# Layer 2 to layer 3 of a mixture of experts: where each unit is weighed, and in which form stored units enter layer 3

### What is the reference?

```python
w = softmax(mean(x, axis=0) @ Wr + br)              # route weight of each expert
h = relu(bn1(einsum('bfd,edh->bfeh', x, W1) + b1))  # layer 1
h = relu(bn2(einsum('bfeh,ehk->bfek', h, W2) + b2)) # layer 2
y = einsum('bfeh,ehd->bfed', h, Wo) + bo            # layer 3
out = x + einsum('bfed,fe->bfd', y, w)
```

### What was edited?

Late units are weighed by VectorE in their layer-2 bank (add the bias, times the route weight), and their high and low parts are then read from that bank; ScalarE's separate relu into `h2` goes for them. Stored units are weighed by GpSimd alone. Every second stored unit enters layer 3 split into three matmuls, as before; the others enter as one float32 matmul, with no high and low part. The order of the work becomes 32 rounds, one late unit each, with one or two stored units in each of rounds 1 to 28.

```diff
-SPLIT_LAG = 6
 LEAD = 5
+ROUNDS = UNITS - STORE
+EARLY_ROUNDS = 28
...
+ADD_ORDER = (0, 2, 1, 3)
...
+def stored_split(a):
+
+    return a % 2 == 1
+
+
+def stored_by(i):
+
+    return min(STORE, (STORE * max(0, i) + EARLY_ROUNDS - 1) // EARLY_ROUNDS)
...
         def acc(b, j):
-            return ps[:, 3 + 2 * (b % 2) + j]
+
+            return ps[:, (3 if b < STORE // UPB else 5) + j]
...
-                for layer, u in REST:
-                    if layer == "weigh":
-                        if weighed_by_pool(u):
-                            weigh(pool, u, weighed_pool)
-                        if u % UPB == BO_AT:
-                            add_bo(u // UPB)
+                for u in range(STORE):
+                    b, e, j = place(u)
+                    pool.wait_ge(route_loaded[e], 16)
+                    pool.wait_ge(h2_ready, u + 1)
+                    pool.tensor_tensor(h2[u][:], h2[u][:], w_buf[:, e, columns(j)], ALU.mult).then_inc(stored_weighed, 1)
+                    if u % (UPB // 2) == BO_AT // 2:
+                        add_bo(ADD_ORDER[u // (UPB // 2)])
...
-                    wait(pe, h2_ready, before(bank2, u) + 1)
-                    if before(bank2, u) < 0:
-                        wait(pe, xm_ready, B if u else 0)
+                    last = before(bank2, u)
+                    if last >= STORE:
+                        pe.wait_ge(h2_lo_ready, last - STORE + 1)
+                    elif last >= 0:
+                        pe.wait_ge(h2_ready, last + 1)
+                    elif u:
+                        pe.wait_ge(xm_ready, B)
...
+                def first_of_layer3():
+
+                    pe.wait_ge(w_lo_ready, 3)
+                    pe.wait_ge(route_T_loaded, 16)
+                    pe.wait_ge(bo_loaded, 16)
+                    for i in range(HALVES):
+                        pe.matmul(acc(B - 1, i), bo[:], route_T[:, columns(i)], start=True, stop=True).then_inc(bo_sum_full, 1)
+
+                def layer3_stored(a):
+
+                    b, e, j = place(a)
+                    if e == 0 and b == 1:
+                        pe.wait_ge(out_ready, j + 1)
+                    z = acc(b, j)
+                    if stored_split(a):
+                        n = split_upto(a)
+                        pe.wait_ge(stored_hi_ready, n + 1)
+                        pe.matmul(z, w_hi[WO][:, e], stored_hi[:, n % 2], start=(e == 0), stop=False)
+                        pe.matmul(z, w_lo[WO][:, e], stored_hi[:, n % 2], start=False, stop=False)
+                        pe.wait_ge(stored_lo_ready, n + 1)
+                        pe.matmul(z, w_hi[WO][:, e], stored_lo[:, n % 2], start=False, stop=(e == E - 1)).then_inc(stored_added, 1)
+                    else:
+                        pe.wait_ge(stored_weighed, a + 1)
+                        pe.matmul(z, wo_raw[:, e], h2[a][:], start=(e == 0), stop=(e == E - 1)).then_inc(stored_added, 1)
+
                 def layer3(u):
                     b, e, j = place(u)
-                    if u == 0:
-                        pe.wait_ge(w_lo_ready, 3)
-                        pe.wait_ge(route_T_loaded, 16)
-                        pe.wait_ge(bo_loaded, 16)
-                        for i in range(HALVES):
-                            pe.matmul(acc(1, i), bo[:], route_T[:, columns(i)], start=True, stop=True).then_inc(bo_sum_full, 1)
-                    if e == 0:
-                        wait(pe, out_ready, HALVES * (b - 2) + j + 1)
-                    if u == UPB:
+                    n = u - STORE
+                    if u == STORE:
                         pe.wait_ge(bo_sum_ready, HALVES)
-                    pe.wait_ge(h2_hi_ready, u + 1)
-                    pe.matmul(acc(b, j), w_hi[WO][:, e], h2_hi[:, u % OUT_SLOTS], start=(e == 0), stop=False)
-                    pe.matmul(acc(b, j), w_lo[WO][:, e], h2_hi[:, u % OUT_SLOTS], start=False, stop=False)
-                    pe.wait_ge(h2_lo_ready, u + 1)
-                    pe.matmul(acc(b, j), w_hi[WO][:, e], h2_lo[:, u % OUT_SLOTS], start=False,
-                              stop=(e == E - 1)).then_inc(acc_added, 1)
-
-                layers = {1: layer1, 2: layer2, 3: layer3}
+                    if e == 0 and b == B - 1:
+                        pe.wait_ge(out_ready, HALVES + j + 1)
+                    z = acc(b, j)
+                    pe.wait_ge(h2_hi_ready, n + 1)
+                    pe.matmul(z, w_hi[WO][:, e], h2_hi[:, n % OUT_SLOTS], start=(e == 0), stop=False)
+                    pe.matmul(z, w_lo[WO][:, e], h2_hi[:, n % OUT_SLOTS], start=False, stop=False)
+                    pe.wait_ge(h2_lo_ready, n + 1)
+                    pe.matmul(z, w_hi[WO][:, e], h2_lo[:, n % OUT_SLOTS], start=False, stop=(e == E - 1)).then_inc(fresh_added, 1)
...
-                for layer, u in REST:
-                    if layer != "weigh":
-                        layers[layer](u)
+                for i in range(ROUNDS + 2):
+                    if i < ROUNDS:
+                        layer2(STORE + i)
+                    if i + 1 < ROUNDS:
+                        layer1(STORE + i + 1)
+                    if i == 0:
+                        first_of_layer3()
+                    for a in range(stored_by(i - 1), stored_by(i)):
+                        layer3_stored(a)
+                    if 1 <= i <= ROUNDS:
+                        layer3(STORE + i - 1)
...
-                    wait(act, h2_lo_ready, u - STORE + 1)
                     act.wait_ge(z2_full, u + 1)
-                    act.activation(h2[u % STORE][:], ps[:, bank2(u)], ACT.Relu, bias=b2_col[:, e:e + 1]).then_inc(h2_ready, 1)
+                    act.activation(h2[u][:], ps[:, bank2(u)], ACT.Relu, bias=b2_col[:, e:e + 1]).then_inc(h2_ready, 1)
 
                 def high2(u):
-                    act.wait_ge(*weighed(u))
-                    wait(act, acc_added, u - OUT_SLOTS + 1)
-                    act.activation(h2_hi[:, u % OUT_SLOTS], h2[u % STORE][:], ACT.Copy).then_inc(h2_hi_ready, 1)
+                    n = u - STORE
+                    act.wait_ge(fresh_weighed, n + 1)
+                    wait(act, fresh_added, n - OUT_SLOTS + 1)
+                    act.activation(h2_hi[:, n % OUT_SLOTS], ps[:, bank2(u)], ACT.Relu).then_inc(h2_hi_ready, 1)
+
+                def high_stored(a):
+
+                    n = split_upto(a)
+                    act.wait_ge(stored_weighed, a + 1)
+                    if n >= 2:
+                        act.wait_ge(stored_added, max(v for v in range(a) if split_upto(v) == n - 2 and stored_split(v)) + 1)
+                    act.activation(stored_hi[:, n % 2], h2[a][:], ACT.Copy).then_inc(stored_hi_ready, 1)
...
-                for layer, u in REST:
-                    if layer in layers:
-                        layers[layer](u)
-                    if layer == "weigh":
-                        if u >= 1:
-                            high2(u - 1)
-                        if u == LEAD + 1:
-                            copy_bo_sum()
-                high2(UNITS - 1)
+                for i in range(ROUNDS):
+                    if i + 1 < ROUNDS:
+                        relu1(STORE + i + 1)
+                    if i == 0:
+                        copy_bo_sum()
+                    for a in range(stored_by(i - 1), stored_by(i)):
+                        if stored_split(a):
+                            high_stored(a)
+                    high2(STORE + i)
...
+                def weigh(u):
+
+                    b, e, j = place(u)
+                    dve.wait_ge(route_loaded[e], 16)
+                    dve.wait_ge(z2_full, u + 1)
+                    dve.scalar_tensor_tensor(ps[:, bank2(u)], ps[:, bank2(u)], b2_col[:, e:e + 1], w_buf[:, e, columns(j)],
+                                             ALU.add, ALU.mult).then_inc(fresh_weighed, 1)
+
                 def low2(u):
-                    dve.wait_ge(h2_hi_ready, u + 1)
-                    dve.tensor_tensor(h2_lo[:, u % OUT_SLOTS], h2[u % STORE][:], h2_hi[:, u % OUT_SLOTS].bitcast(F32),
-                                      ALU.subtract).then_inc(h2_lo_ready, 1)
+                    n = u - STORE
+                    dve.wait_ge(h2_hi_ready, n + 1)
+                    dve.scalar_tensor_tensor(h2_lo[:, n % OUT_SLOTS], ps[:, bank2(u)], 0.0, h2_hi[:, n % OUT_SLOTS].bitcast(F32),
+                                             ALU.max, ALU.subtract).then_inc(h2_lo_ready, 1)
+
+                def low_stored(a):
+
+                    n = split_upto(a)
+                    dve.wait_ge(stored_hi_ready, n + 1)
+                    dve.tensor_tensor(stored_lo[:, n % 2], h2[a][:], stored_hi[:, n % 2].bitcast(F32),
+                                      ALU.subtract).then_inc(stored_lo_ready, 1)
...
-                    dve.wait_ge(bo_added, b + 1)
+                    dve.wait_ge(bo_added, ADD_ORDER.index(b) + 1)
                     for j in range(HALVES):
-                        dve.wait_ge(acc_added, UPB * (b + 1) - HALVES + j + 1)
```

(57 more changed lines are left out.)

### Where does the old version spend its time?

One profiled execution on the slowest core, in us unless ns is written; L12 is line 12 of the kernel. 1 busy time (PEld: TensorE's weight loads), 2 busy tenths in 40 slices (PEclk: granted clock), 3 DMA queues, 4 the chain that ended last, 5 costly groups with the idle time before them and its releaser, 6 DMA issues.

```text
span 290.4 us, 4534 instructions; the slowest of 8 cores (280.8 to 290.4 us)
## 1 busy us (share of the span) xinstructions
PE 232.0 (80%) x1456; PEld 169.6 (58%) x1456; DVE 236.6 (81%) x538; ACT 155.5 (54%) x362; POOL 122.2 (42%) x158
## 2 busy tenths in 40 slices
PE   0055475665899999999999989856779899999894
PEld 0033444345668767787878646533467577777582
DVE  0792494597978979694668659999999999999996
ACT  1110123025463876559865956453367577777681
POOL 3247142088634223315000137899935322332641
PEclk9999999597899999999999995999999999999999
DMA  6999949934008990020000098000001000100101
GB/s 178 302 299 234 364 140 344 357 131 144 2 16 245 254 339 21 0 76 0 0 2 0 6 257 327 2 0 0 0 1 74 0 0 1 72 3 0 72 2 72
DMA packets 7727, 31.52 MB, mean 109 GB/s; under 512 B 1424, under 2 KB 1664, under 8 KB 5656
## 3 DMA queue, kind: packets, MB, share of 16 engines
q1 hardware_dynamic: 7704, 31.23, 32.9%
HBM read 29.09 MB, written 2.14 MB: 108 GB/s over the span
## 4 chain that ended last, share of the span: by engine, by line
DVE 40%; PE 31%; DMA 12%; issue 9%; ACT 3%; POOL 2%; SPq 2%; DVEq 0%; ACTq 0%; POOLq 0%
DVE h_lo L934 15%; DVE h L466 10%; DMA ring<-x_pos 9%; DVE h_lo L929 6%; PE ps L663 3%; PE ps L786 2%; PE ps L638 2%; PE ps L678 2%; DMA bn_rows<-prm 2%; PE ps L665 2%; PE ps L664 2%; PE ps L684 2%; DVE bn L956 2%; PE ps L764 2%; PE ps L731 2%
## 5 line engine op out<-in xcount | busy, mean ns | idle before, releaser
L466 POOL TENSOR_TENSOR h<-h,w_buf 128x512 f32<-128x512 f32 x32 | 53.0, 1673 | 57.5 <-ACT h L827 45.1
L832 ACT ACTIVATE h_hi<-h 128x512 fp32r<-128x512 f32 x64 | 39.9, 627 | 39.9 <-DVE h L466 38.7
L934 DVE TENSOR_TENSOR h_lo<-h,h_hi 128x512 fp32r<-128x512 f32 x64 | 59.4, 936 | 0.0
L956 DVE BATCH_NORM_STATS2 bn<-ring 128x6 f32<-128x256 f32 x128 | 44.6, 409 | 17.4 <-DMA ring<-x_pos 17.4
L827 ACT ACTIVATE h<-ps,b_col 128x512 f32<-128x512 f32 x64 | 43.6, 681 | 18.9 <-PE ps L687 16.4
L929 DVE SCALAR_TENSOR_TENSOR h_lo<-ps,h_hi 128x512 fp32r<-128x512 f32 x56 | 38.1, 682 | 13.2 <-ACT h_hi L821 12.8
L466 DVE TENSOR_TENSOR h<-h,w_buf 128x512 f32<-128x512 f32 x32 | 39.4, 1234 | 0.0
L705 PE MATMUL ps<-h_lo,wo_hi 128*128 128x512 f32 x64 | 27.8, 435 | 13.7 <-DVE h_lo L934 13.2
L821 ACT ACTIVATE h_hi<-ps 128x512 fp32r<-128x512 f32 x56 | 33.1, 591 | 0.6 <-PE ps L665 0.5
L663 PE MATMUL ps<-xn_hi,w_hi 128*128 128x512 f32 x64 | 28.2, 440 | 0.1
L705 PEld LDWEIGHTS ps<-h_lo,wo_hi 128*128 128x128 f32 x64 | 12.2, 191 | 24.7 <-DVE h_lo L934 22.9
(11 more groups left out here) (132 smaller groups left out, 418.6 us busy)
## 6 DMA issues: line engine op xcount, KB each, us to landing
ring<-x_pos SPq DMA_DIRECT2D x16, 1024.0 KB, 12.2
w_buf<-route_rows SPq DMA_DIRECT2D x8, 512.0 KB, 9.5
x_own<-x_own_in SPq DMA_DIRECT2D x4, 512.0 KB, 13.5
x<-x_chan SPq DMA_DIRECT2D x4, 512.0 KB, 14.7
out<-x SPq DMA_DIRECT2D x8, 256.0 KB, 2.1
bn_bc<-bn_rows SPq DMA_DIRECT2D x3, 512.0 KB, 9.0
w_raw<-w SPq DMA_DIRECT2D x2, 512.0 KB, 15.3
wqk_sb<-wqk_T SPq DMA_DIRECT2D x1, 512.0 KB, 14.7
```

What stands on the lines that cost most here:

```text
L466: eng.tensor_tensor(h2[u % STORE][:], h2[u % STORE][:], w_buf[:, e, columns(j)], ALU.mult).then_inc(signal, 1)
L832: act.activation(h2_hi[:, u % OUT_SLOTS], h2[u % STORE][:], ACT.Copy).then_inc(h2_hi_ready, 1)
L934: dve.tensor_tensor(h2_lo[:, u % OUT_SLOTS], h2[u % STORE][:], h2_hi[:, u % OUT_SLOTS].bitcast(F32), ALU.subtract).then_inc(h2_lo_ready, 1)
L956: op = dve.bn_stats(bn6[:, k % 2, h], chunk_view(k)[:, h].rearrange("p c j -> p (c j)"))
```

### How fast was the old version?

| | us |
|---|---|
| median of 3 executions (lowest, highest) | 291.83 (291.31, 293.16) |
| the profiled execution: its own span on the slowest core | 290.4 |
| spans of all cores | 280.8 to 290.4 |

### Did it help?

Run time went up by 5.2%.

The changed kernel takes 307.71 us in the median (306.2 the lowest) against 291.44 us before, both measured in the same series: a ratio of 1.0523, 95% interval 1.0468 to 1.0577. It is slower by 5%. The profiled execution took 306.2 us, with a span of 304.3 us on its slowest core. The medians are over all executions; the ratio and its interval leave out those in which one die ran longer at a lower clock, so it is a little under 307.71 / 291.44.

What follows compares the result with a forecast made beforehand. The prediction took waits in the strict order, with no engine full, to bound the kernel: 172.8 + 4.6 + 73.6 + 36 + 7 + 6 + 6.4 = 306.4 us, plus 1.4 over the span; forecast 307 us, range 299 to 314.

Steps and rivals of the forecast that it cites:

- The main cause: Rounds with a split stored unit: TensorE stands at layer 3 until that unit's parts are made; 4.6 us against about 3.0.
- The path inside such a round: Split round: layer 1 0.7 us plus 0.2, relu and high part 0.6 each, low part 0.7, the rest about 1.8: 4.6 us.
- VectorE is no longer what bounds it: From 172 us on: VectorE needs about 85 us, TensorE 88 us, so no engine is full in the stretch's 118 us.
- The rounds: After the first round: 16 split rounds 73.6 us, 12 float32 rounds 36 us, slowed low parts 7 us.
- low parts slowed by GpSimd: While GpSimd weighs, a low part from SBUF costs 1.49 instead of 0.7 us, in some nine rounds: 7 us.
- The start and the end: Rounds start at 172.8 us; first round with bias sums 4.6; rounds 29 and 30 6; last unit, sum and store 6.4.
- the 1.4 us of time over the span: Whole kernel: 1.4 us added to the summed span of 306.4 us to give the time.
- The size of the float32 matmul: TensorE's 16 float32 matmuls: each put at three steps of 0.23 us, an estimate, within TensorE's 88 us.
- What would have put the time on the other side: If ScalarE's high parts came early enough, TensorE's 88 us would set the stretch: about 272 us; faster by over 1% 0.09.

### Why was the prediction right?

The change was forecast at 307 us, slower; it took 307.7 us, 5.2% over the kernel before (interval 4.7 to 5.8%).

**The main cause, shown.** The forecast said that freeing VectorE would not help, since in the new order TensorE stands, in each of 16 rounds, at a stored unit whose two parts come too late. That is what happened: a round with a split stored unit takes 4.58 us after the change, one with a float32 stored unit 2.93 us. With both parts made one step earlier on ScalarE and VectorE, and not one instruction more or less, the kernel took 277.5 us, and the same round 2.76 us, as much as the steps of its twelve matmuls. With no stored unit split at all it took 277.7 us.

**The path inside such a round: one link was another, of the same length by luck.** The forecast's path was layer 1 of the next unit, its relu on ScalarE, the stored unit's high part behind it, then the low part on VectorE. In the trace the path that ends last goes from the relu (0.61 us) through the layer-1 low part on VectorE (0.69) to the stored low part (0.61); the stored high part, 0.62 us on ScalarE, was done 0.2 us before VectorE was free. The two links take nearly the same time, so 4.6 us came out as 4.58. The difference shows when the high part alone is made earlier: the kernel took 308.8 us, since the low part still came behind the layer-1 low part.

**VectorE is no longer what bounds it: right.** Its work from 172 us on was put at 85 us; its groups after the change add up to 23.5 + 21.8 + 21.4 + 13.9 + 5.2 = 86 us. The 34 us that it lost over the whole kernel became idle time; from 172 us on it idles 28 us ahead of the weighing in the bank alone.

**The rounds: right, with two errors that cancel.** Rounds 1 to 28, each counted from one layer 1 to the next, were forecast at 73.6 us (16 with a split stored unit), 36 us (12 with a float32 one) and 7 us (low parts slowed by GpSimd), 116.6 us; in the trace they run from 177.6 to 293.1, 115.5 us. The 4.6 and 3.0 us of the two kinds were measured as 4.58 and 2.93. The 3.0 was luck in part: it was priced by layer 1, relu, low part and layer 2, but TensorE waits for nothing in that round, and its own matmuls take the 2.93 us. The low parts slowed by GpSimd were over-priced: 7 us in nine rounds were put down, and on the chain of waits it was 3.0 us in six, because GpSimd took 1.35 us for a weighing, not the 1.67 of the kernel before, and was done at 221 us. The lower of TensorE's two clock levels (1.2 GHz, a granted clock of 0.50 of 2.4) was left out of the sum. The windows of the changed kernel in which it shows (engines' busy times, then the granted clock of TensorE):

```profile
core 1: us, PE busy (x) PEld busy (x) DVE busy (x) ACT busy (x) POOL busy (x), PEclk, DMA share, GB/s
172.00:176.00 4.00, 4.00 (x6) 1.26 (x5) 0.69 (x1) 1.20 (x2) 4.00 (x5) 0.50 1.00 339
...
197.00:201.00 4.00, 3.96 (x10) 3.13 (x11) 1.25 (x2) 0.00 (x0) 4.00 (x4) 0.57 0.00 0
201.00:207.00 6.00, 3.87 (x14) 2.18 (x12) 4.34 (x6) 2.69 (x5) 6.00 (x5) 1.00 0.00 0
207.00:211.00 4.00, 3.75 (x9) 2.93 (x10) 1.28 (x3) 0.00 (x0) 4.00 (x4) 0.57 0.00 0
```

In the two later stretches seven matmuls each started 0.43 us apart, where 0.23 is the step at full clock: 14 x 0.2 = 2.8 us. Round 1 began at the lower level too (0.50 until 180 us). Both later stretches came right behind waits of TensorE for a stored unit's high and low part, 1.21 and 0.31 us at 196 us, 1.21 and 1.18 us at 205 us; but 1.21 and 0.47 us at 188 us, and the waits after 221 us, went by at full clock.

**The start and the end: right, the start with two errors that cancel.** The first round was put at 4.6 us from 172.8, a start for which no row was given; it ran from 171.0 to 177.6 us. It was longer because all of it ran at the lower clock level: the bias sums took 3.7 us, for 2.8 before, and the other matmuls had a step of 0.43 us and not 0.23. The two last rounds were put at 6 us and took 5.3, the last unit with sum and store at 6.4 and took 5.9. Together the terms made a span of 306.4 us, and the profiled execution had 304.3. With the 1.4 us of time over the span the sum is 307.8 and not the 307 that was forecast, a slip that changes nothing.

**The size of the float32 matmul** was an estimate of three steps, 0.7 us; it is 0.86, 3.7 steps. The kernel before already had eight float32 matmuls of this shape, in layer 2 of its first units, and at full clock its trace shows 0.86 us for one, so this need not have been estimated. It did not reach the sum, since the float32 round was priced by another way of about the same length. The Trainium skill, "FP8 and Floating Point Precision", section "TensorE Precision Notes", says that a true float32 product takes four passes through the array; the trace's 3.7 steps come near that.

**What would have put the time on the other side: right as a condition.** The forecast said that the time would be about 272 us, set by 88 us of TensorE's work, if the high parts came early enough to hide the chain. With high and low part early it was 277.5; of the 5.5 us between, 2.7 are the 16 float32 matmuls at 0.86 us instead of 0.69 (an estimate from these two numbers). The high part alone did nothing, so the condition as worded was half of it.

What stays open: how much of the 14 us that the kernel with both parts moved has under the kernel before comes from weighing in the bank, and how much from float32 stored units. Neither part was put into the old order alone.

### What carries over to other kernels?

When work is taken off a full engine, look next at the order in which every engine meets its instructions: write one round down as a path through the engines, with the duration of each step, and compare its length with the sum of the fullest engine. An operand that is ready long before it is needed, as these stored units were, should be prepared ahead of the round's fresh work on its engines; queued behind that work, it makes the whole loop wait. When two operands of one matmul stream come late one behind the other, moving the first alone can give nothing, as here (308.8 us for 307.7), and the list of waits puts most of the time down to the first: 15.6 us to the high part, 3.5 us to the low part that held it.

### What did the runs show of the hardware?

- A VectorE operation with both tensors in SBUF was slower while GpSimd worked: on the chain of the changed kernel the stored low part took 0.85 to 1.71 us until 221 us and 0.61 after. The weighing in the bank, with one tensor in PSUM and one in SBUF, took 0.751 to 0.762 us all along. The Trainium skill, "Trainium Architecture — The Big Picture", section "What this means for kernel authors", says that VectorE and GpSimd share a pair of SBUF ports under an exclusive lock; the first of these rows fits that, and that an operation with one operand in PSUM is spared is what the second row adds. No run changed GpSimd's work alone.
- The granted clock of TensorE fell where it waited most in the changed kernel, but not by the waits alone. It was 0.88 to 0.96 in the mean of 180 to 221 us on the eight cores, where the low parts were slow, and 1.00 on all of them from 221 to 290 us, with the same rounds and shorter waits. With no stored unit split it was 1.00 on all cores from 180 to 265 us, and with both parts moved earlier 0.98 to 1.00 from 180 to 275 us. Against a plain rule stands the kernel before: on its slowest core TensorE was busy for 14.5 of the 20 us from 180 to 200 us, with waits of up to 2.8 us between 180 and 290, and the granted clock was 1.00 from 180 to 280 us. What made it fall stays open; no run changed the waits of one round alone.
